# Layer 3 of a four-layer AdaLN-FFN kernel: one of four gate weight pieces moved from VectorE to GpSimd, and two vector steps exchanged

**Profiler page.** The page is one execution under the profiler, slowest core; times in us unless marked ns, Lnnn a source line. Parts: engine busy times, 40 slices in busy tenths (PEclk is TensorE's granted clock), DMA queues, the critical chain, the costliest instruction groups (busy, mean ns, idle before and its releaser), DMA issues.

```text
span 54.9 us, 997 instructions; the slowest of 8 cores (54.0 to 54.9 us)
## 1 busy us (share of the span) xinstructions
PE 46.9 (85%) x310; PEld 37.5 (68%) x310; DVE 44.2 (80%) x125; ACT 38.8 (71%) x75; POOL 27.5 (50%) x58
## 2 busy tenths in 40 slices
PE   1999799999999999999997991999984569999900
PEld 1886689999789888899874540998451445686600
DVE  3037899688999999997859999799999969999320
ACT  1718568979508899969706999899998798656000
POOL 4704893588899655545849590052039980000000
PEclk9999999999999999999999999999999999999999
DMA  0696898999999899999999999986100000000002
GB/s 0 151 239 152 295 302 262 321 307 327 364 281 207 199 340 418 372 338 343 313 339 310 340 358 328 364 298 269 84 0 0 0 0 0 0 0 0 0 24 72
DMA packets 3273, 11.42 MB, mean 208 GB/s; under 512 B 508, under 2 KB 1196, under 8 KB 2628
## 3 DMA queue, kind: packets, MB, share of 16 engines
q1 hardware_dynamic: 2980, 11.18, 64.7%
q10 hardware_dynamic: 288, 0.19, 1.1%
HBM read 11.23 MB, written 0.13 MB: 207 GB/s over the span
## 4 chain that ended last, share of the span: by engine, by line
PE 44%; DVE 26%; ACT 9%; issue 5%; DMA 5%; POOL 5%
PE ps L1010 12%; PE ps L1029 10%; DMA k_own<-in_k_own_in 5%; ACT w_abs_out L494 3%; DVE wg L724 3%; PE ps L1194 3%; DVE hid L885 3%; DVE hid L890 3%; DVE act L937 2%; DVE bn L878 2%; DVE z_t L870 2%; DVE st L704 2%; POOL raw L373 2%; PE ps L1168 2%; ACT w21q L486 2%
## 5 line engine op out<-in xcount | busy, mean ns | idle before, releaser
L965 PE MATMUL ps<-ones 128*128 128x256 f32 (+1 forms) x52 | 15.5, 431 | 1.7 <-DVE ones L727 1.2
L965 PEld LDWEIGHTS ps<-ones 128*128 128x128 f32 x52 | 9.9, 215 | 5.0 <-DVE ones L727 1.2
L373 POOL TENSOR_SCALAR raw<-raw,w_inv 128x1024 f32<-128x1024 f32 (+1 forms) x5 | 5.2, 1034 | 7.5 <-DVE w_inv L688 4.1
L660 DVE TENSOR_TENSOR_SCAN back<-row,ps 128x255 f32<-128x255 f32 x12 | 7.5, 664 | 0.2 <-ACT row L538 0.2
L1010 PE MATMUL ps<-y,up_w 128*128 128x128 f32 x52 | 6.8, 282 | 0.0
L1010 PEld LDWEIGHTS ps<-y,up_w 128*128 128x128 f32 x52 | 6.1, 192 | 0.2
L1029 PE MATMUL ps<-dn_w,h 128*128 128x256 f32 x26 | 6.0, 382 | 0.0
L656 DVE TENSOR_TENSOR_SCAN mix<-ps,row 128x128 f32<-128x128 f32 x16 | 5.9, 405 | 0.0
L1029 PEld LDWEIGHTS ps<-dn_w,h 128*128 128x128 f32 x26 | 4.8, 190 | 0.6
L494 ACT ACTIVATE w_abs_out<-raw 128x512 bf16<-128x512 f32 (+3 forms) x4 | 4.6, 1154 | 0.0
L574 ACT ACTIVATE act<-ps 128x512 f32<-128x512 f32 (+1 forms) x3 | 1.7, 560 | 2.4 <-PE ps L1010 2.2
(11 more groups left out here) (188 smaller groups left out, 116.3 us busy)
## 6 DMA issues: line engine op xcount, KB each, us to landing
gate_raw<-in_w_gate SPq DMA_DIRECT2D x2, 1024.0 KB, 23.3
raw<-in_l_w SPq DMA_DIRECT2D x1, 1024.0 KB, 16.8
rows<-in_rows_in SPq DMA_DIRECT2D x1, 1024.0 KB, 19.9
lin_raw<-in_w_lin SPq DMA_DIRECT2D x1, 1024.0 KB, 26.4
raw<-in_l_w SPq DMA_DIRECT2D x1, 704.0 KB, 14.6
up_w<-in_w_up SPq DMA_DIRECT2D x1, 688.0 KB, 7.6
dn_w<-in_w_dn SPq DMA_DIRECT2D x1, 640.0 KB, 9.4
up_w<-in_w_up SPq DMA_DIRECT2D x1, 512.0 KB, 8.8
```

What stands on the lines that cost most here:

```text
L373: nc.gpsimd.tensor_scalar(raw[i][:, part], raw[i][:, part], w_inv[:, i:i + 1], ROUND, ALU.mult, ALU.add).then_inc(w_round, 1)
L660: return nc.vector.tensor_tensor_scan(back[:, BACK_OF[l], c, k, 0:T - 1][:, ::-1], row[:, c, k, 1:T][:, ::-1], decay(l, c, T - 1), 0.0, AL ...
L965: nc.tensor.matmul(ps[:, bank, 0:w], ones[:, 0:P], ones[:, 0:w], start=True, stop=True)
```

**Starting point.**

| what | before |
|---|---|
| median of 3 runs | 56.49 us (56.47 to 56.65) |
| the profiled execution | 56.7 us |
| its span on the slowest core (core 5) | 54.9 us (all cores 54.0 to 54.9) |
| busy PE, DVE, ACT, POOL | 85%, 80%, 71%, 50% |
| granted TensorE clock | 0.995 to 1.0 on every core |

**Computes.**

```python
x = x + L3_ffn(L3_cond(x, side, side, w, u, cond), w_gating, w_linear)

def L3_ffn(x, w_gating, w_linear):          # x (4,256,256), w_gating (2,256,1024), w_linear (1024,256)
    def qdot(x, w):
        return jnp.dot(x.astype(E4M3), w.astype(E4M3), preferred_element_type=bf16)
    gate_value = gelu(qdot(x, w_gating[0]))
    ff1 = qdot(x, w_gating[1])
    return qdot(gate_value * ff1, w_linear)
```

**Patch.** The fourth piece (linear part, half 1) is clamped in place and then copied to 8 bits by GpSimd, in two instructions between its two clamps of the output weights; TensorE waits for it on a semaphore of its own. VectorE no longer does that piece, and does `narrow(0)` ahead of `gate_product(1)` instead of behind it. The rest of the kernel is as before.

```diff
+            def cap_lin(n):
+                pool.wait_ge(ld_lin, 16)
+                part = slice(n * HALF_C, (n + 1) * HALF_C)
+                nc.gpsimd.tensor_scalar(lin_raw[:, part], lin_raw[:, part], E8MAX, -E8MAX, ALU.min, ALU.max).then_inc(
+                    lin_cap, 1)
+
+            def cast_last_gates():
+                pool.wait_ge(ld_gate[1], 16)
+                last = gate_raw[:, CH:, HALF:]
+                link(nc.gpsimd.tensor_scalar(last, last, E8MAX, -E8MAX, ALU.min, ALU.max))
+                nc.gpsimd.tensor_copy(wg8[:, CH:, HALF:], last, saturate=False).then_inc(w8_last, 1)
...
             inverse_root(2)
-            pool.wait_ge(ld_lin, 16)
-            for n in range(2):
-                part = slice(n * HALF_C, (n + 1) * HALF_C)
-                nc.gpsimd.tensor_scalar(lin_raw[:, part], lin_raw[:, part], E8MAX, -E8MAX, ALU.min, ALU.max).then_inc(
-                    lin_cap, 1)
+            cap_lin(0)
+            cast_last_gates()
+            cap_lin(1)
...
             gate_weights(1, 0)
             gate_weights(0, 1)
-            gate_weights(1, 1)
...
             link(gate_product(0))
             widen(0)
-            product = sent(gate_product(1))
             narrow(0)
-            after(product)
+            link(gate_product(1))
             widen(1)
             narrow(1)
...
-                    pe.wait_ge(w8_gate, 2 * n + part + 1)
+                    if n and part:
+                        pe.wait_ge(w8_last, 1)
+                    else:
+                        pe.wait_ge(w8_gate, 2 * n + part + 1)
```

More of the change, by code:

```diff
@@ L260, in build @@
             sem(n) for n in ("up_done", "act_done", "spread", "weighted", "down_done"))
-        w_abs, w_total, w_scale, w_round, w_quant, w8_gate, w8_lin, lin_cap = (
-            sem(n) for n in ("w_abs", "w_total", "w_scale", "w_round", "w_quant", "w8_gate", "w8_lin",
-                             "lin_cap"))
+        w_abs, w_total, w_scale, w_round, w_quant, w8_gate, w8_last, w8_lin, lin_cap = (
+            sem(n) for n in ("w_abs", "w_total", "w_scale", "w_round", "w_quant", "w8_gate", "w8_last",
+                             "w8_lin", "lin_cap"))
         x_ready, xb_ready, gate_turned, gam_turned, gam_ready, tanh_ready, y_ready, sumsq, rms, inv_rms, dq_ready = (
```

**Predicted.** From 46.9 us VectorE's chain was taken to bound the kernel: three weight pieces, two products, narrowing of half 0. Removing about 0.6 us, not all regained, ends it 0.3 us earlier: 56.20 us, between 56.0 and 56.5.

**Outcome.** The kernel now needs 2.3% more time.

| | before | after |
|---|---|---|
| median | 56.57 us (56.47 to 56.71, 4 runs) | 58.31 us (57.62 to 58.54, 4 runs) |
| ratio after to before | | 1.0226, 95% interval 1.0143 to 1.0309 |
| profiled execution | 56.7 us, span 54.9 us | 57.62 us, span 55.8 us (all cores 55.2 to 55.8) |

The change makes the kernel slower, by about 1.3 us by the ratio (0.8 to 1.7 us by its interval). The medians differ by more, 1.74 us, because two of the four runs after, 58.53 and 58.54 us, had a granted TensorE clock of 0.97 on their slowest core, and the ratio leaves them out.

The account below looks back on a forecast made before the run.

Parts of the forecast that it names:

- Taking the third piece off VectorE's chain behind the input: VectorE's chain of weight pieces before the first product: about 0.6 us removed, of which the first product gains 0.36 us.
- The new tail: Last vector steps, half 0 narrowed before the second product: TensorE's fourth group at 51.2 instead of 51.49, end 0.3 us earlier.
- One spacing of the sum: VectorE's tail: 0.34 us from widening to the next step, taken from old spacings, placing half 0's narrowing at 49.31.
- GpSimd has room: GpSimd between its output clamps: added clamp and copy done at about 46.3 us against a need at 48.6.
- The strongest way to the other side: VectorE's input steps, 44.9 to 48.1: GpSimd's 2.2 us more memory traffic stretches them 0.4 us, time 56.6; slower 0.13.

**Why the prediction was wrong.**

The measured outcome is 58.31 us against 56.57, ratio 1.0226 (1.0143 to 1.0309), where 56.2 us was forecast, between 56.0 and 56.5.

**The main cause.** GpSimd's work at the end grew from two instructions of about 1.1 us to four, and so reached from 45.15 us, where it had ended, to 47.56 us. There it met VectorE instructions on the chain that can't run beside it. The first gate weight piece waited for GpSimd's copy (1.36 us instead of 0.68), GpSimd's last clamp waited for the piece (1.48 us), and the first step y waited for the clamp (1.12 us instead of 0.29). The layer's input came 3.16 us after the first step x (the first of VectorE's two steps that end the layer before) instead of 1.69 us. Four measurements show it: with GpSimd's clamp and copy of the piece taken out, the stretch was 1.68 us and the time 56.34 us, against 56.8 us of the kernel before on the same chip; with nothing but the last clamp moved beside the steps y (the two that make the layer's input from two SBUF tensors) in the kernel before, the layer's input came 0.79 us later and the time was 57.57 us; with the last clamp of the changed kernel held back until VectorE's third gate piece was done, the stretch was 2.33 us and the time 57.18 us; and with one of the two inputs of the steps y in PSUM, and their output too, beside the same clamp, they took 0.28 us each and 0.83 us came back.

**Taking the third piece off VectorE's chain behind the input: right.** The first product of gelu and linear part was forecast 0.36 us earlier. It started 1.68 us after `y8`, the layer's input, instead of 2.01 us, so 0.33 us.

**The new tail, with the narrowing of half 0 ahead of the second product, wins 0.3 us: right in kind, a little high.** The stretch from `y8` to the last vector step went from 5.53 to 5.29 us, 0.24 us, with the change, and to 5.30 us without GpSimd's share of the work. With the collisions gone the whole kernel was faster, ratio 0.9930 (0.9894 to 0.9967). One spacing of the sum was misread: the 0.34 us put between a widening and the next step lay, before the change, between the narrowing of half 0 and the next widening; from a widening to its narrowing it was 0.32 us. The 0.02 us changed nothing.

**GpSimd has room: this step failed.** The prediction found GpSimd free for clamp and copy and put their cost for VectorE at nothing in its sum. As a schedule for GpSimd it held: clamp and copy took 1.03 and 1.04 us and were done at 46.12 us, far ahead of their need. But the step took room on GpSimd's own timeline for freedom of cost; the price was 1.47 us on the way to the layer's input. It was not asked, instruction by instruction, what VectorE does beside GpSimd's new work. The chain of the kernel before shows it: the gate piece at 45.44 us and the steps y at 46.07 us, right behind the old end of GpSimd's work.

**The strongest way to the other side: named, but sized wrongly.** It had GpSimd's added memory traffic stretch VectorE's steps to the input by more than a tenth, 0.4 us, and gave slower a chance of 0.13. What the traces show is no stretching: either nothing (steps x, 0.61 us beside GpSimd as before) or a wait to the end of the other's instruction. Two such waits cost 0.64 and 0.83 us, 1.47 us in all. The Trainium skill has this as a rule in "SBUF — State Buffer", section "Who interferes with whom": the engine that issues first holds the shared ports for its whole instruction. By that rule the price of each collision is the remainder of the other's instruction, and the traces agree to 0.14 us: the copy, begun 0.22 us before the piece, had 0.82 us left and made it 0.68 us longer; the last clamp, itself held up by the piece, had 0.97 us left when the first step y began (46.59 to 47.56) and made that 0.83 us longer.

**What stays open.** The ratio of the change rests on two executions of the changed kernel, 57.62 and 58.09 us. The trace is of the first; what more the second lost was not traced. Nor was it tried to place GpSimd's clamp and copy behind the layer's input, beside VectorE's other gate pieces; what that would cost is not known.

**What to carry to other kernels.**

Before moving work to GpSimd, lay its new instructions on VectorE's timeline and mark every VectorE instruction beside them that reads two SBUF tensors, or clamps or scales one tensor from SBUF to SBUF (here 32-bit numbers clamped to 8 bits, and 16-bit numbers multiplied): on the critical path each can cost most of a GpSimd instruction, here up to 0.83 of 1.04 us. VectorE instructions whose input or one of whose two inputs is in PSUM ran unhindered (the two steps that make x, 0.61 us with and without GpSimd beside them), so GpSimd's work belongs beside those, or the operand into PSUM. The profile doesn't show such a wait as idle time: it is inside the waiting instruction's duration, or stands as "issue" in the chain, so compare the durations of equal instructions.

**What the runs showed of the hardware that was not expected.**

- The exclusion works both ways and in turns. GpSimd's clamp of 128x1024 numbers took 1.03 to 1.04 us alone, 1.41 and 1.48 us where it was asked for during a VectorE gate piece, and then went ahead of the VectorE instruction that came next in line.
- A wait was a little shorter than what the other's record had left. The gate piece lost 0.68 us to a copy with 0.82 us left, the first step y 0.83 us to a clamp with 0.97 us left; the last clamp lost 0.45 us to a gate piece with 0.58 us left.
- A 16-bit step from SBUF to SBUF waits too: with the last clamp held back behind the third gate piece, the first widening (128x512) met it and took 0.37 us instead of 0.29.
- The wait falls on one instruction: of two equal steps y in a row one took 1.12 us and the next 0.28 us.
- The same step with one input in PSUM and one in SBUF, and its output in PSUM, took 0.28 us beside the same clamp that held the two-SBUF form for 1.1 us. The price of the PSUM form was seen one step later: the copy to `y8` took 0.43 us from PSUM and 0.29 us from SBUF.
